# Four graph layers on one core: in the attention streams, VectorE weights the messages right behind its additions, and TensorE does the one-hot products ahead of the softmax products

## The chip, the cores and the metric

One core of a Trainium2 chip runs the whole program in one launch. The time is device microseconds of that core, as a median over runs. A profile is one execution recorded by the hardware profiler. The engines are TensorE (PE, with its weight loads as PEld), VectorE (DVE), ScalarE (ACT), GpSimd (POOL) and SyncE (SP, which here only issues DMAs); each has its own queue, which it works through in order, and they meet through semaphores.

## The reference, cut to what matters

Four message-passing layers over a graph of 6,250 nodes and 100,000 edges, sorted by destination; each is followed by a residual and a layer norm. The diff touches the last two, which are attention layers with four heads of 32 features:

```python
# layer 2
h = einsum('ni,hio->nho', x, W)
e = leaky_relu(e_src[src] + e_dst[dst])                 # per edge and head
e_max = maximum(segment_max(e, dst), 0)
exp_e = exp(e - e_max[dst])
alpha = exp_e / (segment_sum(exp_e, dst)[dst] + 1e-10)
out = segment_sum(alpha[..., None] * h[src], dst)
# layer 3
e_att = (nodes @ Ws + bs)[senders] + edges @ We + be
recv = (nodes @ Wr + br)[receivers]
logits = einsum('ehd,do->eho', mish(e_att + recv), attn_w) + attn_b
w = softmax of logits over the edges of one receiver
out = segment_sum(w * e_att, receivers)
```

## The kernel before

The 100,000 edges are padded to 98 groups of 1,024 edges (GT = 8 tiles of 128). Seven groups are a chunk; the softmax over destinations is worked out once for each of the 14 chunks, as a scan over the sorted edges with a running maximum and sum that is carried from chunk to chunk. `attention` (L1270) is called once for layer 2 and once for layer 3.

All engines run the same sequence of steps, `over_ring` (L102). In step p each engine works on several groups at once, each at another age: `p.group(k)` is the group that entered k steps ago, `p.chunk(k)` the chunk whose last group did so (it is there in one step of seven, else None). The ring has 14 slots (two chunks); the first turn and the tail are written out, the turns between are a hardware loop whose body is 14 steps.

What happens to a group, with its age in steps (layer 3; layer 2 is one step shorter before the softmax):

- age 0: GpSimd gathers the 1,024 source rows into `V[slot]` by eight indirect DMAs (L1377); it must first wait until the message of the group 14 back is weighted (`msg_ok`). SP loads the indices, the edge features `ef` and the places `rel`. VectorE writes the one-hot matrix of the destinations, `hotT` (`places`, L1592).
- age 1: TensorE expands the destinations' rows over the edges with `hotT`, and in layer 3 adds the edge product (L1450, L1452; in layer 2 only the four scores of each head, L1440).
- age 2: VectorE makes the scores (`edge_scores`, layer 2, L1547 and L1551) or the edge sum (`edge_sums`, layer 3, L1557), which ScalarE turns into mish in five passes (L1406 to L1414).
- age 3 (layer 3): VectorE makes the logits (`edge_logits`, L1563 to L1575).
- chunk ages `soft` to `soft + 3` (8 to 11 in layer 2, 9 to 12 in layer 3): the softmax, in pieces on VectorE: `run_max`, then `chain_max` and `shift`, then `run_sum` and `chain_sum`, then `share`. Between them stand small products and transposes on TensorE (L1460, L1465, L1469, L1482, L1486, L1487, L1493) and two exponentials on ScalarE (L1418, L1420).
- age `mix` (12 or 13): VectorE weights the rows, `weigh` (L1583), into the one message buffer `msg`; ScalarE makes a one-hot matrix `hot` of the edges' places in a window of nodes (L1398, L1401); TensorE multiplies the two, the one-hot products (L1476), into the one PSUM buffer `psA`.
- age `mix + 1`: VectorE adds the eight windows to the two accumulators, alternately, `add_windows` (L1538), after rescaling them at a chunk's first group (L1533).

The order in a step is written out by hand, for each engine by itself. VectorE: additions, scores or sum and logits, `chain_max`, `run_sum`, `share`, weighing, places, `run_max`, `shift`, `chain_sum`. TensorE: expansion, the transposes of the logits, the carried maximum (L1465), the ends of the sums (L1469), the one-hot products, the ends of the maxima (L1482), the scale and the carried sum, the transposes of the weights.

The weighing waits for the weights of its chunk and for the one-hot products of the group before, which read `msg`. The one-hot products wait for the message, for `hot`, and for the additions of the group before, which read `psA`.

Of the kernel before, what the change touches and what calls it, by code (L numbers as in the profile page):

```python
# [24 lines left out]
P = 128  # L25
N, E, F = 6250, 100000, 128
HEADS, HD = 4, 32
GT = 8
# [1241 lines left out]
def attention(nc, g, d, layer):  # L1270
# [6 lines left out]
    with ExitStack() as c:  # L1277
# [6 lines left out]
        soft, mix = (8, 12) if layer == 2 else (9, 13)  # L1284
# [5 lines left out]
        msg, hot, lr = sb("msg", [P, GE]), two("hot", [P, GE]), two("lr", [P, GT])  # L1290
# [13 lines left out]
        consts, cleared, go, hotT_ok, score_ok, lr_ok, away_ok, hot_ok, msg_ok, win_ok, added = (  # L1304
            sem(x) for x in ("consts", "cleared", "go", "hotT_ok", "score_ok", "lr_ok", "away_ok", "hot_ok", "msg_ok", "win_ok", "added"))
# [3 lines left out]
        win = g.psA  # L1309
# [24 lines left out]
        def adds_through(t):  # L1334

            return GT * (t.n + 1) + 2 * (t.chunk + 1)

        with nc.Block() as block:
# [84 lines left out]
            @block.tensor  # L1423
            def _(eng):
                eng.wait_ge(consts, 16 * len(loads))
                if layer == 2:
                    eng.wait_ge(tail_ok, 1)
                else:
                    eng.wait_ge(vec, 2)
                    eng.matmul(aw_ps, g.ones_row[:, :], aw[:, 0:HD], start=True, stop=True).then_inc(aw_ok, 1)  # L1430

                def step(p):
                    if layer == 2 and (t := p.group(1)) is not None:
                        block0 = load_ints(nc, PE, g.block0, t.n, NB - 1)
                        eng.wait_ge(hotT_ok, 2 * t.n + 2)
                        wait_ranked(eng, own_in, t)
                        wait_pos(eng, e_ok, t.n - 1)
                        for k in range(GT):
                            for b in range(2):
                                ins = eng.matmul(dst[t.pair][:, HEADS * k:HEADS * k + HEADS], hotT[t.pair][:, b, P * k:P * k + P],  # L1440
                                                 g.xe[:, :, :].rearrange("p b w -> p (b w)")[:, bass.ds(block0[k] * W + W * b + F, HEADS)],
                                                 start=(b == 0), stop=(b == 1))
                        ins.then_inc(ed_ok, 1)
                    if layer == 3 and (t := p.group(1)) is not None:
                        block0 = load_ints(nc, PE, g.block0, t.n, NB - 1)
                        eng.wait_ge(ef_in[t.pair], 16 * (t.half + 1))
                        eng.wait_ge(hotT_ok, 2 * t.n + 2)
                        wait_pos(eng, X_ok, t.n - 1)
                        for k in range(GT):
                            eng.matmul(Xp[t.pair][:, P * k:P * k + P], ef[t.pair][:, P * k:P * k + P], we[:, :], start=True, stop=False)  # L1450
                            for b in range(2):
                                ins = eng.matmul(Xp[t.pair][:, P * k:P * k + P], hotT[t.pair][:, b, P * k:P * k + P],  # L1452
                                                 g.recv[:, bass.ds(block0[k] * F + F * b, F)], start=False, stop=(b == 1))
                        ins.then_inc(sum_ps, 1)
                    if (k := p.chunk(soft)) is not None:

                        eng.wait_ge(score_ok, CG * (k.c + 1))
                        wait_pos(eng, soft_ok, SOFT_OPS * (k.c - 1) + 14)
                        for j in range(2):
                            ins = eng.transpose(logits[:, P * j:P * j + P], scores[k.side][:, j].rearrange("p q h -> p (q h)"), g.ident[:, :])  # L1460
                        ins.then_inc(logits_ps, 1)
                    if (k := p.chunk(soft + 1)) is not None:

                        eng.wait_ge(soft_ok, SOFT_OPS * k.c + 6)
                        eng.matmul(carried, e4[:, :], top[k.side][:, :], start=True, stop=True).then_inc(carry_ps, 1)  # L1465
                    if (k := p.chunk(soft + 2)) is not None:

                        eng.wait_ge(soft_ok, SOFT_OPS * k.c + 17)
                        eng.matmul(ends, hsel[:, :], spread[:, :, :].rearrange("s a q -> s (a q)"), start=True, stop=True).then_inc(ends_ps, 1)  # L1469
                    if (t := p.group(mix)) is not None:  # L1470
                        eng.wait_ge(msg_ok, t.n + 1)
                        eng.wait_ge(hot_ok, t.n + 1)
                        if (before := p.group(mix + 1)) is not None:
                            eng.wait_ge(added, adds_through(before))
                        for k in range(GT):
                            ins = eng.matmul(win[:, P * k:P * k + P], msg[:, P * k:P * k + P], hot[t.pair][:, P * k:P * k + P],  # L1476
                                             start=True, stop=True)
                        ins.then_inc(win_ok, 1)
                    if (k := p.chunk(soft)) is not None:

                        eng.wait_ge(soft_ok, SOFT_OPS * k.c + 3)
                        eng.matmul(ends, hsel[:, :], spread[:, :, :].rearrange("s a q -> s (a q)"), start=True, stop=True).then_inc(ends_ps, 1)  # L1482
                    if (k := p.chunk(soft + 2)) is not None:

                        eng.wait_ge(soft_ok, SOFT_OPS * k.c + 24)
                        eng.matmul(scale_ps, hx[:, :], scale, start=True, stop=True)  # L1486
                        eng.matmul(carried, e4[:, :], den[k.side][:, :], start=True, stop=True).then_inc(carry_ps, 1)  # L1487
                    if (k := p.chunk(soft + 3)) is not None:

                        eng.wait_ge(soft_ok, SOFT_OPS * k.c + 32)  # L1490
                        pairs = weights_ps[:, k.side].rearrange("p (q j) h -> p j q h", j=2)
                        for j in range(2):
                            ins = eng.transpose(pairs[:, j], alpha[:, P * j:P * j + P], g.ident[0:SR, 0:SR])  # L1493
                        ins.then_inc(alpha_ps, 1)
                over_ring(eng, step, mix)

            @block.vector
            def _(eng):
# [24 lines left out]
                def add_windows(p):  # L1523
                    if (t := p.group(mix + 1)) is not None:
                        rank0 = load_ints(nc, DVE, g.rank0, t.n, N)
                        so_far = adds_through(t) - GT
                        if t.j == 0:

                            eng.wait_ge(carry_ps, 2 * t.chunk + 2)
                            wait_pos(eng, added, so_far - 2)  # L1530
                            for sums in (g.acc, acc_b):
                                cols = bass.ds(rank0[0], 1)
                                eng.tensor_tensor(sums[:, cols], sums[:, cols], scale_ps, ALU.mult).then_inc(added, 1)  # L1533
                        eng.wait_ge(win_ok, t.n + 1)
                        for k in range(GT):
                            sums, cols = (g.acc, acc_b)[k % 2], bass.ds(rank0[k], P)
                            wait_pos(eng, added, so_far + k - 1)
                            eng.tensor_tensor(sums[:, cols], sums[:, cols], win[:, P * k:P * k + P], ALU.add).then_inc(added, 1)  # L1538
# [142 lines left out]

                def step(p):
                    add_windows(p)
                    if layer == 2:
                        edge_scores(p)
                    else:
                        edge_sums(p)
                        edge_logits(p)
                    if (k := p.chunk(soft + 1)) is not None:
                        chain_max(k)  # L1690
                    if (k := p.chunk(soft + 2)) is not None:
                        run_sum(k)
                    if (k := p.chunk(soft + 3)) is not None:
                        share(k)
                    weigh(p)
                    places(p)
                    if (k := p.chunk(soft)) is not None:
                        run_max(k)
                    if (k := p.chunk(soft + 1)) is not None:
                        shift(k)  # L1700
                    if (k := p.chunk(soft + 2)) is not None:
                        chain_sum(k)
# [101 lines left out]
```

## Time and profile before

| | |
|---|---|
| median of 3 runs | 6146.63 us (6140.89 to 6158.04) |
| profiled execution | 6151.53 us, span 6149.7 us |
| PE busy | 4215.2 us (69%) |
| DVE busy | 4103.9 us (67%) |
| POOL busy | 3942.3 us (64%) |
| ACT busy | 2916.0 us (47%) |
| mean granted TensorE clock | 0.741 of full speed |

Layer 2's first gather starts at 3440.4 us of the span and its last one at 4449.0; layer 3's at 4717.8 and 5924.2. "Busy" counts instructions; register loads, branches and semaphore waits are not counted. A wait is put down to the engine that released it last; "issue" is idle time for which the profile shows no releaser. A granted clock of 1.00 is TensorE's upper level (2.4 GHz), 0.50 the lower one.

### The profile page before, as it was taken

The page shows a single profiled execution, that of the slowest core. Times are in us where ns is not written, and L with a number is a line of the kernel's source. Part 1 is how long each engine was busy: PE and PEld are TensorE (multiplying, and loading weights), DVE is VectorE, ACT ScalarE, POOL GpSimd, SP SyncE. Part 2 cuts the span into 40 slices and gives each one's busy share as a digit, 9 for nine tenths or more (in the row PEclk, how much of TensorE's full clock was granted, in tenths as well). Part 3 has the DMA queues.
Part 4 walks back from the last instruction along what each step waited for, and adds up shares of the span by engine and source line. Part 5 has one row for each costly group of instructions (what it writes and reads, how often), then busy time and mean ns, then how long its engine had stood idle before and what let it go on. Part 6 is the DMA issues. An engine that isn't in the chain of part 4 may idle for free. (4 is left out here: it accounts for less than half of the span.)

```text
span 6149.7 us, 89108 instructions
## 1 busy us (share of the span) xinstructions
PE 4215.2 (69%) x22663; PEld 3451.4 (56%) x22664; DVE 4103.9 (67%) x7351; ACT 2916.0 (47%) x4702; POOL 3942.3 (64%) x3442
## 2 busy tenths in 40 slices
PE   5146666665688888888837489988844777777762
PEld 4123333334566666666625489988834676776651
DVE  9369999995455555555534156555555788888875
ACT  0068888882244444444411033333321676777761
POOL 0367777774388888888840777777704766666633
PEclk5578999896688888888855555556566888888875
DMA  0186666763255555555533233333302433333321
GB/s 10 23 247 216 215 215 215 219 215 97 78 92 92 92 93 96 92 92 95 92 68 84 74 85 85 86 90 86 76 15 77 130 112 108 110 109 109 110 57 42
DMA packets 562705, 660.62 MB, mean 107 GB/s; under 512 B 132735, under 2 KB 411296, under 8 KB 562336
## 3 DMA queue, kind: packets, MB, share of 16 engines
q1 hardware_dynamic: 325090, 394.91, 20.9%
q0 software_dynamic: 197568, 223.52, 19.9%
q10 hardware_dynamic: 39776, 38.80, 2.1%
q8 instruction: 143, 2.34, 0.2%
q14 instruction: 128, 1.05, 0.1%
HBM read 519.55 MB, written 137.37 MB: 107 GB/s over the span
## 5 line engine op out<-in xcount | busy, mean ns | idle before, releaser
L1195 POOL DMA_INDIRECT sums<-fs_total_b,fs_to_b x392 | 617.7, 1576 | 119.9 <-issue 97.6
L1195 POOL DMA_INDIRECT sums<-fs_total_a,fs_to_a x392 | 612.2, 1562 | 119.6 <-issue 92.7
L1377 POOL DMA_INDIRECT at_V<-table,at_idx_a x392 | 411.8, 1051 | 200.6 <-issue 109.1
L1538 DVE TENSOR_TENSOR acc<-acc,psA 128x128 f32 x784 | 226.3, 289 | 467.9 <-PE psA L1476 448.5
L467 POOL DMA_INDIRECT G_a<-in_x,idx_a x392 | 406.4, 1037 | 203.9 <-issue 129.4
L1377 POOL DMA_INDIRECT at_V<-table,at_idx_b x392 | 407.3, 1039 | 200.2 <-issue 141.9
L467 POOL DMA_INDIRECT G_b<-in_x,idx_b x392 | 414.5, 1057 | 123.7 <-issue 123.7
L1377 POOL DMA_INDIRECT at_V<-table_heads,at_idx_a x392 | 386.3, 986 | 119.4 <-issue 118.8
L1377 POOL DMA_INDIRECT at_V<-table_heads,at_idx_b x392 | 384.6, 981 | 119.4 <-issue 117.3
L1476 PE MATMUL psA<-at_hot_a,at_msg 128*128 128x128 f32 x1568 | 335.6, 401 | 164.0 <-DVE at_msg L1583 163.6
L1155 DVE TENSOR_TENSOR fs_away<-fs_away,fs_first 128x8 f32<-128x8 f32 x98 | 16.4, 167 | 604.4 <-DMA sums<-fs_total_a,fs_to_a 302.6
L1476 PE MATMUL psA<-at_hot_b,at_msg 128*128 128x128 f32 x1568 | 326.1, 392 | 134.0 <-DVE at_msg L1583 131.0
L1476 PEld LDWEIGHTS psA<-at_hot_a,at_msg 128*128 128x128 f32 x1568 | 312.6, 305 | 178.1 <-issue 132.5
L1476 PEld LDWEIGHTS psA<-at_hot_b,at_msg 128*128 128x128 f32 x1568 | 302.7, 296 | 149.8 <-issue 116.2
L1440 PE MATMUL psC<-xe,at_hotT_a 128*128 x1568 | 274.8, 312 | 76.5 <-DVE at_hotT_a L1592 76.0
L1440 PEld LDWEIGHTS psC<-xe,at_hotT_a 128*128 128x128 f32 x1568 | 275.7, 276 | 78.8 <-issue 78.0
L1398 ACT ACTIVATE at_hot_a<-iota_row,at_lr_a 128x128 f32<-128x128 f32 x784 | 239.7, 388 | 120.8 <-PE psA L1476 118.9
L1440 PE MATMUL psC<-xe,at_hotT_b 128*128 x1568 | 279.6, 315 | 25.2 <-DVE at_hotT_b L1592 11.5
L1440 PEld LDWEIGHTS psC<-xe,at_hotT_b 128*128 128x128 f32 x1568 | 279.9, 280 | 29.0 <-issue 28.5
L1398 ACT ACTIVATE at_hot_b<-iota_row,at_lr_b 128x128 f32<-128x128 f32 x784 | 239.7, 388 | 104.5 <-PE psA L1476 102.6
L1247 PE MATMUL psA<-fs_f_a,fs_wf 21*128 21x512 f32 x196 | 153.0, 920 | 171.9 <-DVE fs_soft_b L1161 162.3
L1452 PE MATMUL psD<-recv,at_hotT_b 128*128 x1568 | 260.1, 292 | 0.0
(436 smaller groups left out, 12406.1 us busy)
## 6 DMA issues: line engine op xcount, KB each, us to landing
dist_a<-in_ew SPq DMA_DIRECT2D x49, 512.0 KB
dist_b<-in_ew SPq DMA_DIRECT2D x49, 512.0 KB
ef_a<-in_ef SPq DMA_DIRECT2D x49, 512.0 KB
ef_b<-in_ef SPq DMA_DIRECT2D x49, 512.0 KB
rows<-rows_sb_a SPq DMA_DIRECT2D x49, 512.0 KB
rows<-rows_sb_b SPq DMA_DIRECT2D x49, 512.0 KB
fs_row_a<-in_src SPq DMA_DIRECT2D x49, 512.0 KB
fs_row_b<-in_src SPq DMA_DIRECT2D x49, 512.0 KB
```

Of the source, the lines that this page charges most:

```text
L467: pool.indirect_dma_start(rows[t.slot][:, k * width:(k + 1) * width], None, table, bass.IndirectOffsetOnAxis(ap=idx[t.slot][:, k:k + 1], a ...
L1155: eng.tensor_tensor(away[:, :], away[:, :], first[:, :], ALU.mult).then_inc(first_ok, 1)
L1195: pool.indirect_dma_start(d["sums"][k % NA], bass.IndirectOffsetOnAxis(ap=to[t.slot][:, k:k + 1], axis=0), total[t.slot][:, P * k:P * k + ...
L1247: ins = eng.matmul(psum_half(z, h), wf1[:, :], f20[t.slot][:, 512 * h:512 * h + 512], start=True, stop=True)
L1377: pool.indirect_dma_start(V[t.slot][:, k * W:(k + 1) * W], None, table, bass.IndirectOffsetOnAxis(ap=idx[t.pair][:, k:k + 1], axis=0)).the ...
L1398: ins = eng.activation(hot[t.pair][:, P * k:P * k + P], g.iota_row[:, :], ACT.Square, bias=lr[t.pair][:, k:k + 1], scale=-1.0)
L1440: ins = eng.matmul(dst[t.pair][:, HEADS * k:HEADS * k + HEADS], hotT[t.pair][:, b, P * k:P * k + P], g.xe[:, :, :].rearrange("p b w -> p ( ...
L1452: ins = eng.matmul(Xp[t.pair][:, P * k:P * k + P], hotT[t.pair][:, b, P * k:P * k + P], g.recv[:, bass.ds(block0[k] * F + F * b, F)], star ...
L1476: ins = eng.matmul(win[:, P * k:P * k + P], msg[:, P * k:P * k + P], hot[t.pair][:, P * k:P * k + P], start=True, stop=True)
L1538: eng.tensor_tensor(sums[:, cols], sums[:, cols], win[:, P * k:P * k + P], ALU.add).then_inc(added, 1)
```

## The change

On VectorE, `weigh(p)` moves from behind `share` to right behind `add_windows(p)`, ahead of the scores or the edge sum. On TensorE the block of the one-hot products moves up, from behind the ends of the sums to right behind the expansion, ahead of the transposes of the logits, the carried maximum and the ends of the sums. No instruction, buffer or wait is added or taken away.

```diff
             def step(p):   # TensorE
                     ... expansion
-                    if (k := p.chunk(soft)) is not None:
-                        ... transposes of the logits
-                    if (k := p.chunk(soft + 1)) is not None:
-                        ... carried maximum
-                    if (k := p.chunk(soft + 2)) is not None:
-                        ... ends of the sums
                     if (t := p.group(mix)) is not None:
                         eng.wait_ge(msg_ok, t.n + 1)
                         eng.wait_ge(hot_ok, t.n + 1)
                         ... one-hot products
                         ins.then_inc(win_ok, 1)
+                    if (k := p.chunk(soft)) is not None:
+
+                        eng.wait_ge(score_ok, CG * (k.c + 1))
+                        wait_pos(eng, soft_ok, SOFT_OPS * (k.c - 1) + 14)
+                        for j in range(2):
+                            ins = eng.transpose(logits[:, P * j:P * j + P], scores[k.side][:, j].rearrange("p q h -> p (q h)"), g.ident[:, :])
+                        ins.then_inc(logits_ps, 1)
+                    if (k := p.chunk(soft + 1)) is not None:
+
+                        eng.wait_ge(soft_ok, SOFT_OPS * k.c + 6)
+                        eng.matmul(carried, e4[:, :], top[k.side][:, :], start=True, stop=True).then_inc(carry_ps, 1)
+                    if (k := p.chunk(soft + 2)) is not None:
+
+                        eng.wait_ge(soft_ok, SOFT_OPS * k.c + 17)
+                        eng.matmul(ends, hsel[:, :], spread[:, :, :].rearrange("s a q -> s (a q)"), start=True, stop=True).then_inc(ends_ps, 1)
                     if (k := p.chunk(soft)) is not None:
                         ... ends of the maxima, and the rest as before
@@
                 def step(p):   # VectorE
                     add_windows(p)
+                    weigh(p)
                     if layer == 2:
                         edge_scores(p)
                     else:
@@
                     if (k := p.chunk(soft + 3)) is not None:
                         share(k)
-                    weigh(p)
                     places(p)
```

## Rows read from the trace of the kernel before

**Rows 1.** Stretches: length, busy us (instructions) by engine, granted clock, DMA share, GB/s.
```profile
3600.00:4400.00 800.00, 722.09 (x3898) 705.12 (x3898) 480.36 (x1392) 293.90 (x803) 610.63 (x622) 0.59 0.36 86
4852.26:5926.96 1074.70, 784.17 (x5545) 752.75 (x5544) 901.73 (x1754) 765.82 (x1285) 716.01 (x681) 0.85 0.38 110
...
```
**Rows 2.** Waits of VectorE and GpSimd, 4852.26 to 5926.96: us, times, longest.
```profile
DVE acc L1538 <- PE psA L1476: 119.2, 64, 2.9
DVE acc L1533 <- issue: 16.1, 5, 3.6
DVE acc L1538 <- issue: 13.9, 15, 2.6
...
DVE at_V L1557 <- DMA at_V<-table,at_idx_a: 1.1, 1, 1.1
...
POOL at_V L1377 <- DVE at_msg L1583: 134.2, 58, 5.8
```
**Rows 3.** Waits of GpSimd and VectorE in layer 2, 3600 to 4400.
```profile
POOL at_V L1377 <- issue: 187.4, 615, 0.3
POOL at_V L1377 <- DVE at_msg L1583: 0.9, 3, 0.3
...
DVE at_e L1547 <- DMA at_V<-table_heads,at_idx_a: 43.3, 26, 3.3
DVE at_e L1547 <- DMA at_V<-table_heads,at_idx_b: 33.2, 22, 2.8
```
**Rows 4.** VectorE in order of time, one step: start, length, line, operation, [idle before].
```profile
5305.52 1.22 DVE L1557 TENSOR_TENSOR at_V<-psD,at_V 128x1024 f32<-128x1024 f32 x1
...
5310.56 1.21 DVE L1583 TENSOR_TENSOR at_msg<-at_V,psB 128x1024 f32<-128x1024 f32 x1
...
5311.69 1.41 DVE L1592 TENSOR_SCALAR at_hotT_b<-at_rel_b,iota_col 128x1024 f32<-128x1024 bf16 x2
...
5314.30 0.29 DVE L1538 TENSOR_TENSOR acc<-acc,psA 128x128 f32 x1 [1.20 <-PE psA L1476]
...
5315.97 1.22 DVE L1557 TENSOR_TENSOR at_V<-psC,at_V 128x1024 f32<-128x1024 f32 x1
```
**Rows 5.** TensorE in order of time: products, one expansion, two blocks at the lower clock, transposes.
```profile
5311.96 2.05 PE L1476 MATMUL psA<-at_hot_a,at_msg 128*128 128x128 f32 x16 [2.76 <-DVE at_msg L1583]
...
5335.83 0.26 PE L1482 MATMUL psB<-at_spread,at_hsel 112*4 112x56 f32 x2 [0.59 <-DVE at_spread L1606]
5336.80 0.46 PE L1450 MATMUL psD<-at_we,at_ef_b 128*128 128x128 f32 x2 [0.71 <-issue]
...
5341.79 0.61 PE L1452 MATMUL psD<-recv,at_hotT_b 128*128 x4
...
5345.59 3.78 PE L1476 MATMUL psA<-at_hot_b,at_msg 128*128 128x128 f32 x16 [1.23 <-DVE at_msg L1583]
...
5364.83 1.06 PE L1452 MATMUL psD<-recv,at_hotT_b 128*128 x4
...
5366.11 1.06 PE L1452 MATMUL psD<-recv,at_hotT_b 128*128 x4
...
5379.73 0.58 PE L1493 MATMUL psB<-ident,at_alpha 112*128 112x112 f32 x2
```
**Rows 6.** GpSimd in order of time, in layer 3: issues of gathers.
```profile
5018.03 1.37 POOL L1377 DMA_INDIRECT at_V<-table,at_idx_b  x1 [5.82 <-issue]
...
5401.66 1.36 POOL L1377 DMA_INDIRECT at_V<-table,at_idx_b  x1 [2.61 <-DVE at_msg L1583]
5403.33 0.94 POOL L1377 DMA_INDIRECT at_V<-table,at_idx_b  x1 [0.30 <-issue]
5404.58 0.94 POOL L1377 DMA_INDIRECT at_V<-table,at_idx_b  x1 [0.30 <-issue]
```
**Rows 7.** VectorE's wait for the one-hot products in layer 3's drain (5926.96 to 6038.4), then in layer 2's (4440 to 4532).
```profile
DVE acc L1538 <- PE psA L1476: 46.6, 14, 4.0
...
DVE acc L1538 <- PE psA L1476: 38.8, 11, 5.6
```

More of the change, by code:

```diff
@@ L1454, in step @@
                         ins.then_inc(sum_ps, 1)
+                    if (t := p.group(mix)) is not None:
+                        eng.wait_ge(msg_ok, t.n + 1)
+                        eng.wait_ge(hot_ok, t.n + 1)
+                        if (before := p.group(mix + 1)) is not None:
+                            eng.wait_ge(added, adds_through(before))
+                        for k in range(GT):
+                            ins = eng.matmul(win[:, P * k:P * k + P], msg[:, P * k:P * k + P], hot[t.pair][:, P * k:P * k + P],
+                                             start=True, stop=True)
+                        ins.then_inc(win_ok, 1)
                     if (k := p.chunk(soft)) is not None:
@@ L1469, in step @@
                         eng.matmul(ends, hsel[:, :], spread[:, :, :].rearrange("s a q -> s (a q)"), start=True, stop=True).then_inc(ends_ps, 1)
[L1470 to L1478, printed above, removed]
                     if (k := p.chunk(soft)) is not None:
```

## The prediction

> **What bounds the kernel now.** I read the page's forty slices first, then the busy times by stage, then the waits of the two stages that the diff touches, and last single steps in order of time. The diff touches both attention layers and nothing else, and they have different limits.
>
> Layer 2: GpSimd is the bound. Over 800 us in the middle of that stage it waited for nothing but its own issue: 615 gaps of 0.3 us, and 0.9 us for weighed messages in all [rows 3]. VectorE is busy 480 of those 800 us [rows 1] and waits for gathered rows 43.3 and 33.2 us [rows 3]: it stands behind the gathers. An earlier message can't make these gathers faster.
>
> Layer 3: the body (from the first rescaling of the accumulators, at 4852.26, to the one at 5926.96, twelve chunks of seven groups, 89.6 us each) is VectorE's. It is busy 902 of 1074.7 us, and GpSimd now waits for it, 134.2 us in 58 waits for the message that frees a slot [rows 1, 2]. VectorE's own idle time there is mostly one wait: the first addition of a step waits for TensorE's one-hot products, 119.2 us in 64 waits; 13.9 us more stand before the same line with no releaser shown, and they lie behind products too [rows 2].
>
> One step shows why [rows 4]: from the start of the edge sum to the start of the weighing 5.04 us, weighing 1.13 us to the next start, the places 1.41 us, then 1.20 us idle until the products end, then eight additions in 1.67 us. The products start when the message is done and take 2.05 us at the upper clock, 3.78 us at the lower [rows 5]; only the 1.41 us of the places cover them. Where softmax work follows the places, it covers more, so the wait is not in every step.
>
> **The change part by part.**
>
> 1. VectorE's weighing moves from behind sum, logits and softmax pieces to right behind the additions. No instruction is added or removed; the 1.13 us stay on VectorE's path. The message exists 5.04 us earlier in its step (more in steps with softmax pieces). Behind it now lie 5.04 + 1.41 = 6.45 us of VectorE's work, where 1.41 us lay before. The products want at most 3.78 us plus the wait for TensorE itself, so the idle 119.2 + 13.9 = 133.1 us of the body go: 1074.7 - 133.1 = 941.6 us, 78.5 us for each chunk. Bounds: nothing goes (0), all goes (133.1). I take all, and charge what comes instead in parts 3 and 4.
>
> What is late next? A step without softmax work then lasts 5.04 + 1.13 + 1.41 + 1.67 = 9.25 us on VectorE. TensorE in it needs 0.71 us between works, 5.6 us for the expansion with the edge product (first start 5336.80 to last end 5342.40) and 2.05 us for the one-hot products [rows 5]: 8.4 us at the upper clock. It fits with 0.9 us to spare.
>
> 2. The edge sum starts 1.13 us later after the additions, and ScalarE's mish starts from it. ScalarE is busy 765.8 us in the body [rows 1], 9.1 us for each of the 84 groups, against 941.6 / 84 = 11.2 us of VectorE. I cost this at nothing; it is covered by 2.1 us a group. If the cover were gone, the price would be the 1.13 us in 84 groups, 95 us. The weighing of a chunk's first group also waits for the transposed weights. They wait for the last softmax piece of the step before; between that piece and the weighing stand the places and the additions, 3.1 us, against 0.58 us of transposes [rows 4, 5]: nothing.
>
> 3. TensorE's one-hot products go ahead of three softmax products. The instructions are the same, but what is queued behind the products now waits for them: the carried maximum, for which VectorE's shift piece waits, and the ends, for which its chain of sums waits. The worst place is the step of the carried maximum, since TensorE can begin its expansion only after the run of maxima, which ends VectorE's step before. From there it needs 1.0 us to the expansion (5335.83 to 5336.80), 5.6 us for it and 2.05 us for the products, 8.7 us at the upper clock [rows 5]. VectorE has 1.67 + 1.13 + 5.04 = 7.8 us before the chain of maxima, and that chain and the places (1.41 us) after it, 9.2 us at the least, until the shift piece asks [rows 4]: no wait. At the lower clock eight blocks at a pitch of 1.28 us and 3.78 us of products make 15.0 us, and VectorE waits some 5.8 us [rows 5]. Bounds: 0 and 5.8 us a chunk, 0 and 70 us in the body. The granted clock is 0.85 there [rows 1], and closing gaps on TensorE should not lower it; I take 1 us a chunk, 12 us, near the lower end, because the expansion of this very step stands at the upper clock in the rows.
>
> 4. GpSimd. Its gather of a group waits for the weighing fourteen groups back, which comes earlier: a gain, if anything. Its own pace is 1.25 us an issue, and 1.36 instead of 0.94 us for an issue that meets VectorE's places, once a group; 5.82 instead of 0.30 us once a turn of two chunks [rows 6]. A chunk is 56 x 1.25 + 7 x 0.42 + 2.8 = 75.7 us, under 78.5 + 1. So VectorE stays the bound, by 4 us in 79. The cover is thin, and a rival below.
>
> The Trainium skill, page "SBUF — State Buffer", section "Who interferes with whom", says that a VectorE instruction in a two-port mode and GpSimd shut each other out for the whole instruction. That bears on the places. The trace shows a stretch of 0.42 us, less than the 1.41 us that the pair of them would block by this rule [rows 4, 6].
>
> 5. The 16.1 us before the rescaling with no releaser, five times, up to 3.6 us [rows 2], stand where the ring's loop returns (GpSimd has its 5.82 us of the same kind once a turn [rows 6]). I leave them in: the order of work doesn't touch them. The page "Runtime: NRT & Kernel Launch" of the Trainium skill, section "Instruction fetch mechanics", says that a taken branch out of the fetched window stalls the engine, which agrees with this reading. Were they a wait for TensorE instead, the gain would be 16 us more.
>
> 6. SP's loads of edges and places wait for TensorE's expansion, which stays first in its step; the waits of VectorE in the body name no such load [rows 2]. I cost them at nothing; a load that came late would be paid in full.
>
> 7. The drains, where no gathers follow. In layer 3's last 111.4 us the additions wait 46.6 us in 14 steps [rows 7]. The last seven have only the weighing ahead of the products, before and after: 7 x 4.0 = 28 us at the longest wait stay. 18.6 us are in the first seven; of these, two steps keep a wait of about 3.8 us, since the softmax piece now waits for products of low clock: I take 11 us gained (bounds 0 and 19). Layer 2's drain has 38.8 us in 11 waits; six of about 4 us stay, and the first hangs on the last gather: 5 us gained (bounds 0 and 10). In layer 2's middle the same softmax delays exist, but VectorE's 76 us of waiting for gathers absorb them: 0.
>
> **Sum.** Body 133.1 - 12 = 121, drains 11 + 5: 137 us. The profiled execution took 6151.5 us (span 6149.7); 6151.5 - 137 = 6014.5 us. The median of the runs shown is 4.9 us below it: 6010 us.
>
> **Rivals.**
>
> - *Softmax products late.* The step of part 3 always meets the lower clock: 70 us back instead of 12. Gain 133 - 70 + 16 = 79 us, 6068 us. For: that step's own one-hot products took 3.78 us [rows 5]. Against: the gaps of TensorE that precede them shrink.
> - *GpSimd becomes the bound.* If the places block GpSimd for their full 1.41 us, a chunk is 56 x 1.25 + 7 x 1.41 + 2.8 = 82.7 us: body 992 us, gain 82.5 + 16 = 98 us, 6048 us. For: the 4 us of cover. Against: the 0.42 us in the row. The rule of the Trainium skill's page "SBUF — State Buffer" would give the same, if it held to the full.
> - *The wait only moves.* Another of VectorE's inputs (an edge sum's rows, a load, mish) ends as late as the products did: about 6147 us. For: GpSimd, ScalarE and TensorE are each busy within about a fifth of VectorE's time [rows 1]. Against: no such wait above 1.1 us is in the body now.
> - *Slower.* TensorE stays at the lower clock through the body, as it mostly does in layer 2 (0.59 [rows 1]). Then a step is 0.7 + 10.2 + 3.78 = 14.7 us of TensorE, a chunk 102.9 us against 89.6: 12 x 13.3 = 160 us lost, 16 gained in the drains, 6291 us. A step at the upper clock is 8.4 us, a chunk 58.8; so it decides from the point where some 70% of the steps are low, (89.6 - 58.8) / (102.9 - 58.8); a granted clock of 0.85 means about 30% of the time now. Against: the expansion of layer 3 has full-width operands and gets denser.
>
> **How the numbers follow.** Forecast 0.66, softmax products late 0.14, GpSimd 0.10, only moves 0.05, slower 0.05. A measurement of this kernel tells 0.3%, 18 us, from no change. The first three are all faster by more: 0.90; same 0.05; slower 0.05. The range: 5988 us with everything gained (133 + 19 + 7) to 6078 us, somewhat above the late softmax products; only the last two cases and a part of the tails lie outside. The forecast's own range is 5990 to 6045.
>
> **What would show it.** In the changed profile, chunks of layer 3 at 79 to 80 us instead of 89.6; VectorE's wait for the one-hot products near zero in the body and unchanged at about 4 us in the last seven steps; new waits, if any, before the shift piece (line of the picked carry) and the chain of sums; GpSimd waiting for messages far less, perhaps not at all; layer 2's pace unchanged, with GpSimd waiting for nothing. The forecast is wrong if VectorE waits for gathered rows instead (GpSimd bound), if its waits before the shift piece pass 3 us a chunk, or if TensorE's granted clock in the body falls below 0.8.

## The result, and the profile after

The changed kernel takes 6109.1 us (median of 5 runs, 6101.56 to 6121.09) against 6146.6 us: 0.994 of the time before, interval 0.9921 to 0.9959. The forecast was 6010 us, and the range ended at 6078. It is faster, but by 0.6% instead of 2.2%.

The profiled execution took 6101.56 us (span 6099.8), 50.0 us less than that of before. From the starts of the first gathers, the rescalings (L1533) and the sum of the two accumulators that ends a layer (L1705) in VectorE's and GpSimd's order of time, stage by stage:

| | before, us | after, us | difference |
|---|---|---|---|
| up to layer 2's first gather (not touched) | 3440.4 | 3431.7 | -8.7 |
| layer 2, first gather to first rescaling | 119.0 | 117.8 | -1.2 |
| layer 2, body (12 chunks) | 866.2 | 918.4 | **+52.3** |
| layer 2, drain | 108.8 | 113.1 | +4.2 |
| between the layers | 183.4 | 181.8 | -1.6 |
| layer 3, first gather to first rescaling | 134.5 | 138.0 | +3.5 |
| layer 3, body (12 chunks) | 1074.7 | 982.9 | **-91.8** |
| layer 3, drain | 111.4 | 104.6 | -6.8 |

Layer 3 gained most of what was forecast for it. Layer 2, for which nothing was forecast in its middle, lost more than half of that again. First the stretches of after (columns as in [rows 1]): layer 2's body, layer 3's body.

```profile
3549.49:4467.93 918.44, 842.08 (x4194) 821.35 (x4193) 517.87 (x1501) 315.67 (x865) 685.13 (x694) 0.56 0.34 83
4900.75:5883.66 982.91, 742.71 (x5545) 712.46 (x5544) 901.88 (x1754) 766.21 (x1285) 699.18 (x683) 0.87 0.41 120
```

And layer 2's body of before, in the same columns:

```profile
3559.44:4425.59 866.15, 781.40 (x4202) 762.91 (x4201) 518.40 (x1501) 316.97 (x865) 661.09 (x674) 0.59 0.36 86
```

**Layer 3.** Waits of after in the body, VectorE's and then GpSimd's; they answer to [rows 2].

```profile
DVE acc L1538 <- issue: 30.2, 37, 1.0
DVE acc L1533 <- issue: 19.0, 5, 4.2
DVE at_picked L1628 <- PE psB L1474: 2.8, 6, 0.5
...
DVE acc L1538 <- PE psA L1461: 1.9, 6, 0.4
...
POOL at_V L1377 <- DMA at_idx_b<-in_srcG: 25.3, 11, 4.8
POOL at_V L1377 <- DVE at_msg L1583: 24.7, 17, 2.3
POOL at_V L1377 <- DMA at_idx_a<-in_srcG: 21.3, 9, 5.4
```

The wait for the one-hot products, 119.2 us, is 1.9 us. The chunk fell from 89.6 to 81.9 us, and VectorE's busy time is the same to 0.2 us: all of the 92 us was idle time. The wait before the picked carry, which the forecast priced at 12 us, is 2.8 us. But the wait with no releaser before the first addition did not go: 13.9 us in 15 waits became 30.2 us in 37. And GpSimd, which waits less for messages, now waits 46.6 us for the loads of its indices, where it waited 2.7 us before.

In the drain the wait of [rows 7], 46.6 us in 14, is 27.8 us in 8; three waits for softmax products, of 3.2, 3.2 and 2.7 us, are new.

**Layer 2.** Waits of after in the body, VectorE's, GpSimd's, TensorE's:

```profile
DVE acc L1538 <- PE psA L1461: 190.8, 46, 8.6
DVE at_picked L1628 <- PE psB L1474: 63.1, 12, 6.0
DVE at_both L1598 <- PE psB L1469: 50.2, 12, 5.9
DVE acc L1538 <- issue: 28.5, 37, 0.9
DVE at_e L1547 <- DMA at_V<-table_heads,at_idx_a: 14.3, 4, 5.3
DVE at_den_a L1610 <- PE psB L1478: 13.6, 6, 2.3
DVE at_den_b L1610 <- PE psB L1478: 13.0, 6, 2.2
DVE at_e L1547 <- DMA at_V<-table_heads,at_idx_b: 10.9, 3, 4.8
...
POOL at_V L1377 <- DVE at_msg L1583: 21.2, 12, 3.6
...
PE psC L1440 <- issue: 24.7, 28, 2.7
PE psB L1482 <- DVE at_spread L1606: 20.1, 12, 1.7
PE psB L1486 <- DVE at_small L1664: 13.2, 12, 1.1
```

The same of before:

```profile
DVE acc L1538 <- PE psA L1476: 233.1, 84, 8.1
DVE at_e L1547 <- DMA at_V<-table_heads,at_idx_a: 51.4, 29, 3.3
DVE at_e L1547 <- DMA at_V<-table_heads,at_idx_b: 37.7, 25, 2.8
DVE at_both L1598 <- PE psB L1460: 4.6, 4, 2.4
...
DVE at_picked L1628 <- PE psB L1465: 2.8, 3, 1.9
...
PE psA L1476 <- DVE at_msg L1583: 44.9, 33, 4.3
```

Read the releasers. Before, VectorE also waited 89.1 us for gathered rows: GpSimd ended last, and TensorE itself stood 44.9 us for messages, so it had time to spare. After, the waits for rows are 25.2 us; VectorE waits three times a chunk for softmax products (63.1 + 50.2 + 26.6 = 139.9 us, before 7.4 us in the two lines that show), GpSimd waits for VectorE, and TensorE waits 0.2 us for messages. The bound went from GpSimd to TensorE. One place in order of time shows how (start, length, line, [idle before]), TensorE's rows, then VectorE's:

```profile
4038.92 3.78 PE L1461 MATMUL psA<-at_hot_b,at_msg 128*128 128x128 f32 x16
4042.49 0.63 PE L1469 MATMUL psB<-ident,at_scores_b 128*112 128x128 f32 x2
4044.80 0.35 PE L1482 MATMUL psB<-at_spread,at_hsel 112*4 112x56 f32 x2 [1.68 <-DVE at_spread L1606]
4045.99 6.98 PE L1440 MATMUL psC<-xe,at_hotT_b 128*128 x32 [0.84 <-issue]
4052.83 3.76 PE L1461 MATMUL psA<-at_hot_a,at_msg 128*128 128x128 f32 x16
4056.53 0.62 PE L1474 MATMUL psB<-at_top_b,at_e 4*112 4x58 f32 x2
...
4043.23 0.69 DVE L1598 TENSOR_TENSOR_SCAN at_both<-at_masks,psB 112x256 f32<-112x256 bf16 x1 [2.82 <-PE psB L1469]
...
4044.53 0.22 DVE L1606 TENSOR_TENSOR at_spread<-at_qsel,at_both 112x56 f32<-112x56 f32 x1
4045.61 0.29 DVE L1538 TENSOR_TENSOR acc<-acc,psA 128x128 f32 x1 [0.85 <-issue]
...
4057.19 0.22 DVE L1628 TENSOR_TENSOR at_picked<-psB,at_sel 112x58 f32<-112x58 f32 x1 [6.02 <-PE psB L1474]
```

The transposes of the logits start only when the products have been issued. VectorE, done with all else, stands 2.82 us for them; its run of maxima follows; TensorE, with nothing left to put between, stands 1.68 us for its end, then 0.84 us more, and its next two works take 6.98 + 3.76 us, over which VectorE stands 6.02 us for the carried maximum. Before, the products lay between the transposes and the ends of the maxima, and covered the run.

TensorE's busy time in the body grew by 60.7 us, and its idle time fell by 8.4 (84.8 to 76.4): together the 52.3. The growth is in one line, the expansion (columns: busy us and mean ns, idle before). After:

```profile
L1440 PE MATMUL psC<-xe,at_hotT_b 128*128 x1338 | 271.8, 340 | 18.2 <-issue 16.0 <-DVE at_hotT_b L1592 2.1
L1440 PE MATMUL psC<-xe,at_hotT_a 128*128 x1344 | 247.7, 321 | 11.7 <-issue 8.8 <-DVE at_hotT_a L1592 3.0
```

Before:

```profile
L1440 PE MATMUL psC<-xe,at_hotT_b 128*128 x1344 | 230.9, 308 | 11.9 <-issue 9.1 <-DVE at_e L1547 2.7
L1440 PE MATMUL psC<-xe,at_hotT_a 128*128 x1344 | 226.0, 305 | 0.0
```

519.5 against 456.9 us for the same work: more expansions ran at the lower level (mean granted clock 0.56 against 0.59). That one line is larger than the whole loss. So the profile alone leaves two readings, a queue order that uses up TensorE's slack, or a lower clock that makes it the bound. The experiments go on from there.

### The profile page after: what moved, and what is told of

Read it like the earlier page. It is cut to its first block and busy times, and to the rows that moved or that the text cites. A ratio compares the mean times of both kernels' runs of the same rounds, so it can differ in the third digit from the quotient of the medians.

```text
span 6099.8 us, 89108 instructions
## 1 busy us (share of the span) xinstructions
PE 4233.6 (69%) x22663; PEld 3467.4 (57%) x22664; DVE 4104.5 (67%) x7351; ACT 2913.5 (48%) x4702; POOL 3929.0 (64%) x3442
## 5 line engine op out<-in xcount | busy, mean ns | idle before, releaser
L1440 PE MATMUL psC<-xe,at_hotT_a 128*128 x1568 | 296.5, 326 | 87.5 <-DVE at_hotT_a L1592 78.2
L1440 PEld LDWEIGHTS psC<-xe,at_hotT_a 128*128 128x128 f32 x1568 | 296.6, 295 | 90.9 <-issue 90.3
L1440 PE MATMUL psC<-xe,at_hotT_b 128*128 x1568 | 321.7, 342 | 32.1 <-issue 16.0
L1440 PEld LDWEIGHTS psC<-xe,at_hotT_b 128*128 128x128 f32 x1568 | 321.0, 317 | 37.4 <-issue 36.8
L1461 PE MATMUL psA<-at_hot_b,at_msg 128*128 128x128 f32 x1568 | 289.4, 361 | 60.8 <-ACT at_hot_b L1401 32.7
L1461 PE MATMUL psA<-at_hot_a,at_msg 128*128 128x128 f32 x1568 | 288.6, 360 | 46.8 <-DVE at_msg L1583 30.2
L1461 PEld LDWEIGHTS psA<-at_hot_b,at_msg 128*128 128x128 f32 x1568 | 272.1, 270 | 65.7 <-DVE at_msg L1583 43.3
L1461 PEld LDWEIGHTS psA<-at_hot_a,at_msg 128*128 128x128 f32 x1568 | 271.9, 269 | 51.2 <-DVE at_msg L1583 32.8
L1452 PE MATMUL psD<-recv,at_hotT_b 128*128 x1568 | 274.2, 304 | 0.0
L1452 PE MATMUL psC<-recv,at_hotT_a 128*128 x1568 | 273.4, 304 | 0.0
```

## The experiments

Ratios are against the kernel before, run beside them; "us a chunk" is the mean of a body's twelve chunks (before: 72.2 in layer 2, 89.6 in layer 3; after: 76.5 and 81.9).

**Each half alone.** `e1_vector_only` leaves TensorE's order as before:

```diff
 def step(p):   # TensorE
     ... expansion, transposes of the logits, carried maximum, ends of the sums
+    ... one-hot products (back behind the ends of the sums)
 def step(p):   # VectorE
     add_windows(p)
     weigh(p)
```

> The weighing goes right behind the additions; TensorE keeps its order of before. Theory A (TensorE's new order costs layer 2: its softmax products now stand behind 3.8 us of one-hot products, at the lower clock): layer 2 is back at the pace of before, 72 to 73 us a chunk in place of 76.5, and layer 3 keeps most of its gain, 82 to 84 us a chunk; 6050 to 6065 us. Theory B (the earlier weighing delays the scores and the places, and by them TensorE's expansion in layer 2): layer 2 stays at 76 to 77 us a chunk; about 6100 us.

6096.68 us, ratio 0.9886 (0.9869 to 0.9902). Layer 3 takes 83.7 us a chunk with 50.4 us of waits for the products; layer 2 takes 73.4, and VectorE waits there 175 us for gathered rows: it is behind GpSimd as before. The time is above the 6065 us expected at most; before, on that chip, took 6162.76 us, 16 more than above. Layer 2's body:

```profile
3567.67:4448.35 880.68, 799.79 (x4211) 778.30 (x4210) 522.59 (x1502) 316.99 (x865) 676.07 (x672) 0.58 0.32 85
```

It is 14.5 us longer than before, and GpSimd's own issues are 15.0 us longer (676.1 against 661.1), with the same pauses of 0.3 us between them. The issues that overlap VectorE's places took 1.21 us in the mean, before 1.08; all others took 0.95 us in both. The longest one, GpSimd's row and then VectorE's:

```profile
4219.30 2.48 POOL L1377 DMA_INDIRECT at_V<-table_heads,at_idx_b  x1 [0.30 <-issue]
4219.55 1.41 DVE L1592 TENSOR_SCALAR at_hotT_a<-at_rel_a,iota_col 128x1024 f32<-128x1024 bf16 x2
```

So the earlier weighing has a price of its own in layer 2: by these rows it moves the places to where they hold up GpSimd's issues longer.

`e2_tensor_only` leaves VectorE's order as before:

```diff
 def step(p):   # VectorE
     add_windows(p)
-    weigh(p)
     ... scores or sums, chain_max, run_sum, share
+    weigh(p)
     places(p)
```

> TensorE's new order alone; VectorE weights late, as before. Theory A: layer 2 at 76 us a chunk or more, since the softmax products stand behind the one-hot products and these now wait for a later message; layer 3 slower than before for the same reason, some 3 to 4 us for each of two pieces a chunk: 95 us a chunk in place of 89.6; 6200 to 6300 us. Theory B: layer 2 at 72 us a chunk, layer 3 not slower than before; about 6147 us.

6296.07 us, ratio 1.0212 (1.0195 to 1.0229). Layer 3 takes 94.1 us a chunk, layer 2 77.8. The new order of TensorE costs in both layers by itself: the softmax products stand behind products that wait for a late message. With the early message it gains in layer 3 (83.7 to 81.9) and still costs in layer 2 (73.4 to 76.5). So in layer 2 14.5 of the 52.3 us come with VectorE's half alone, through GpSimd's issues, and the rest comes with TensorE's half.

**Both halves, in layer 3 only.**

```diff
-    ... one-hot products / weigh(p) at the new place
+    if layer == 3:
+        ... one-hot products / weigh(p) at the new place
     ...
+    if layer == 2:
+        ... one-hot products / weigh(p) at the old place
```

> Both edits in layer 3 only; layer 2 runs the order of before. If the two layers are independent (theories A and B alike): layer 2 at 72.2, layer 3 at 81.9 us a chunk, the loss of 55 us in layer 2 goes: 6050 to 6060 us. Rival: the loss in layer 2 isn't from the order there but from a lower granted clock in that run; then layer 2 stays at 76 us a chunk: about 6105 us.

6070.06 us, ratio 0.9851 (0.9835 to 0.9868): layer 2 at 72.0 us a chunk, layer 3 at 82.1. So the changed kernel's loss is all in layer 2, and the two layers do not depend on each other.

**Less work for TensorE in layer 2.** `e4_half_products` leaves out four of the eight one-hot products of each of layer 2's groups:

```diff
-for k in range(GT):
+for k in range(0, GT, 2 if layer == 2 else 1):
```

> The changed kernel, in which layer 2 computes only four of the eight one-hot products of a group. Theory A (TensorE's expansion and products, 6.8 and 3.76 us at the lower clock, fill the 10.3 us that GpSimd needs for a group, and VectorE waits for them): with 1.9 us less in each step layer 2 falls to 72 to 73 us a chunk, and the waits before the shift piece, the run of maxima and the chain of sums fall from 127 us to under 80. Theory B (VectorE's order delays the expansion): layer 2 stays above 75 us a chunk.

6053.79 us, one run (before on that chip 6162.76). Layer 2:

```profile
3560.07:4438.23 878.16, 782.94 (x3528) 747.37 (x3527) 522.51 (x1501) 316.39 (x865) 673.25 (x673) 0.50 0.32 84
```

73.2 us a chunk, with the order of after, at a granted clock of 0.50, the lower level throughout. VectorE's waits for softmax products fell from 139.9 to 11.6 us, and GpSimd's issues, 673.3 us, with their pauses fill the body again. So TensorE's work was the bound, and the lower level alone does not cost time where TensorE has time to spare.

**Which softmax product?** `e6_carried_first` puts layer 2's carried maximum back ahead of the products, since its wait (63.1 us) is the largest of the new ones:

```diff
     ... expansion
+    if layer == 2:
+        ... carried maximum
     ... one-hot products
     ... transposes of the logits
-    ... carried maximum
+    if layer == 3:
+        ... carried maximum
```

> The changed kernel with one of the three softmax products of layer 2, the carried maximum, back ahead of the one-hot products. Theory A: VectorE's wait before the shift piece (63 us of layer 2's twelve chunks) falls under 5 us, the waits before the run of maxima (50 us) and the chain of sums (27 us) stay within 10 us, and GpSimd's slack takes up more of the rest: layer 2 at 73.5 to 75 us a chunk in place of 76.5, some 20 to 35 us less than the changed kernel. Rival: TensorE is full there at the lower clock, so the wait only moves to the additions: the one-hot products come as much later as the carried maximum earlier, and layer 2 stays at 76 to 77 us a chunk.

6111.48 us, ratio 0.9946 (0.9931 to 0.9961): nothing gained. Layer 2 takes 76.9 us a chunk. The wait for the carried maximum fell to 28.8 us, and that for the one-hot products rose from 190.8 to 245.4. The wait moved and did not go, as the rival had it: VectorE meets a backlog of TensorE wherever it next needs a product. The clock moved too, to 0.53 from 0.56: TensorE was idle 56.1 us instead of 76.4, but its expansions took 543.0 us instead of 519.5.

`e7_round_trips` puts the transposes and the ends of the sums ahead of the products instead, `e8_transposes_first` the transposes alone:

```diff
     ... expansion
+    if layer == 2:
+        ... transposes of the logits
+        ... ends of the sums          (e7_round_trips only)
     ... one-hot products
-    ... transposes of the logits
+    if layer == 3:
+        ... transposes of the logits
```

> The changed kernel; in layer 2 the transposes of the logits and the ends of the sums go back ahead of the one-hot products, the carried maximum stays behind them. Theory E (TensorE is full in layer 2, and what it lost is its own idle time: with the one-hot products ahead, nothing lies between a softmax product and the next one that waits for VectorE's answer to it, 20.1 us before the ends of the maxima, 13.2 us before the scale and 15.6 us more before expansions whose register reads now show): both round trips are covered by one-hot products again, layer 2 falls from 76.5 to 72.5 to 73.5 us a chunk although the carried maximum, with the longest wait of VectorE (63 us), is still behind; 6060 to 6080 us. Rival A (VectorE's waits for softmax products are the loss): the 63 us stay, layer 2 at 75 us a chunk or more.

6060.11 us, ratio 0.9858 (0.9842 to 0.9875); layer 2 at 72.7 us a chunk.

> As e7_round_trips, but only the transposes of the logits go back ahead of the one-hot products in layer 2. Theory E: the 20.1 us before the ends of the maxima go and a part of the register reads with them, the 13.2 us before the scale stay; layer 2 at 74 to 75 us a chunk, between the changed kernel and e7_round_trips. Rival A: no more than what VectorE's wait before the run of maxima (50 us) is worth, and as with the carried maximum nothing comes of it: 76 to 77 us a chunk.

6061.89 us, ratio 0.9855 (0.9839 to 0.9871), more than was expected of it: one step of seven on TensorE, two instructions moved, and layer 2 is at 72.5 us a chunk. Its body:

```profile
3561.85:4432.42 870.57, 795.50 (x4214) 773.20 (x4213) 526.03 (x1502) 316.31 (x865) 666.06 (x672) 0.60 0.36 86
```

And the groups of its TensorE there, where the expansion takes 470.3 us (after: 519.5), and the transposes (L1460) wait 18.3 us for scores, which is TensorE's slack again:

```profile
L1440 PE MATMUL psC<-xe,at_hotT_b 128*128 x1344 | 245.2, 319 | 16.4 <-issue 11.1 <-DVE at_hotT_b L1599 5.1
L1440 PE MATMUL psC<-xe,at_hotT_a 128*128 x1344 | 225.1, 304 | 8.3 <-DVE at_hotT_a L1599 4.9 <-issue 3.2
...
L1460 PE MATMUL psB<-ident,at_scores_a 128*112 128x128 f32 x12 | 4.0, 438 | 11.1 <-DVE at_scores_a L1558 11.1
L1460 PE MATMUL psB<-ident,at_scores_b 128*112 128x128 f32 x12 | 4.0, 436 | 7.2 <-DVE at_scores_b L1558 7.2
```

With the cover between the transposes and the ends of the maxima back, 47.9 of the 52.3 us are back, and GpSimd is the bound again (its issues, 666.1 us, with their pauses fill the body). So the place of the transposes is the cause. The path is less direct than theory E has it: TensorE's idle time in the body hardly changed (76.4 to 75.1 us, now waits for scores and for `hot`, which it can afford), and 46.6 of the 47.9 us are busy time, for more expansions ran at the upper level. The 28.5 us with no releaser before VectorE's additions are no cause here: 25.9 us of the kind stand in `e8_transposes_first` too. The ends of the sums behind the products cost nothing that shows (72.7 against 72.5).

**Order or clock?** Chunks with the same granted clock tell it in part. One chunk of layer 2 at 0.52, of after and of before:

```profile
4391.61:4467.93 76.32, 71.98 (x342) 70.29 (x341) 43.07 (x126) 26.39 (x73) 56.01 (x56) 0.52 0.34 81
```
```profile
3776.38:3849.35 72.97, 70.21 (x340) 68.92 (x340) 43.26 (x126) 26.40 (x72) 55.91 (x57) 0.52 0.36 86
```

At one granted clock, and with nearly the same number of matmuls in the window, the order of after takes 3.4 us more (its other chunk at 0.52, 76.7 us, 3.7 more); the mean loss of a chunk is 4.4. All chunks agree: those of before took 70.9 to 73.2 us at 0.52 to 0.64, whatever their clock; those of after took 75.8 to 79.9 us at 0.50 to 0.59, and only its first two, at 0.66 and 0.62, took 73.4 and 72.7. The clock goes with the order as well: in layer 2's body it was 0.53 to 0.57 in the three runs with all transposes behind the products and the work unchanged (after, `e2_tensor_only`, `e6_carried_first`), and 0.58 to 0.60 in the six with the transposes ahead of them (before, `e1_vector_only`, `e3_layer3_only`, `e5_ranks_early`, `e7_round_trips`, `e8_transposes_first`).

`e9_filler` then tried the other side, more work for TensorE, to see what the clock does. It adds one matmul a tile, whose result nothing uses, to layer 2's expansion:

```diff
+eng.matmul(g.psD[:, 0:F], g.ident[:, :], g.xe[:, 0, 0:F], start=True, stop=True)
```

> The changed kernel with one more matmul in each of the eight tiles of layer 2's expansion (128x128, fp32, its result is used by nothing), so TensorE has more work of a denser kind and everything else stays. Theory order: layer 2's loss is TensorE's backlog behind the one-hot products, and the lower granted clock (0.56 against 0.59) only follows from it. Then more work makes the backlog longer: over 77 us a chunk against 76.5, granted clock in layer 2 below 0.65, VectorE's waits before the picked carry and the logits together over 113 us. Rival clock: the loss comes from the granted clock itself, and denser work raises it. Then the granted clock of layer 2's body is 0.70 or more and a chunk takes 73.5 us or less, in spite of the work added. Layer 3 stays at 82 us a chunk under both.

6208.28 us, one run (before on that chip 6146.6). Layer 2's body takes 85.6 us a chunk:

```profile
3552.80:4580.33 1027.53, 966.67 (x5566) 950.91 (x5565) 516.94 (x1501) 315.71 (x865) 680.72 (x694) 0.65 0.32 75
```

The clock rose to 0.65, where the first theory had expected less than that, and the waits before the picked carry and the logits rose to 103.5 + 56.4 = 159.9 us. The rival's 73.5 us did not come, but nor did its condition: the clock did not reach 0.70. That TensorE is the bound holds; between order and clock this run does not decide. Why the expansions run at the lower level more often in one order than in the other stays open; no run here sets the clock by itself.

**The idle time that stayed in layer 3.** The 30.2 us stand in 36 of 37 cases at one place: the step before ended in a softmax piece (in layer 2's rows above, L1606 and then 0.85 us with no releaser). There VectorE reads the eight rank registers that the additions need as addresses; the trace has one such read in each of the 84 steps, 0.60 us long:

```profile
L473 DVEq TENSOR_LOAD <-rank x84: 591/598/611, 4910.9 to 5882.5; - x84
```

Behind the 1.41 us of the places the reads stay hidden; behind a piece of 0.2 us they do not. `e5_ranks_early` is `e3_layer3_only` with layer 3's reads ahead of the last softmax pieces, and the additions at the end of the step:

```diff
 def step(p):   # VectorE, layer 3
-    add_windows(p)                     (its first line: rank0 = load_ints(...))
     weigh(p)
     edge_sums(p)
     ... logits, chain_max, run_sum, share
     places(p)
+    rank0 = ranks(p, mix)
     ... run_max, shift, chain_sum
+    add_windows(p, mix, rank0)
```

> Both edits in layer 3 only, as in e3_layer3_only, and there VectorE reads the ranks of its additions into registers ahead of the last softmax pieces of a step instead of right before the additions (the additions close a step instead of opening the next; the order of the engine's work is the same). Theory C (the 30 us of idle time without a releaser, 37 times 0.8 us before the additions of layer 3, are these register reads, which show only behind a step that ends with a softmax piece): that idle time falls under 5 us, layer 3 goes from 82 to about 79.7 us a chunk, 25 to 30 us less than e3_layer3_only. Rival D (it is the latency of the waits between the last softmax piece and the additions): layer 3 stays at 82 us a chunk, no difference.

6026.6 us (6024.42 to 6031.05), ratio 0.9807 (0.9793 to 0.982), below before and after by their ratios. Layer 3's body:

```profile
4850.65:5810.02 959.37, 734.40 (x5560) 704.45 (x5558) 901.68 (x1754) 765.49 (x1285) 706.49 (x683) 0.89 0.42 123
```

VectorE's waits in it:

```profile
DVE at_msg L1592 <- issue: 17.5, 5, 4.0
DVE at_picked L1637 <- PE psB L1478: 7.4, 8, 1.3
...
DVE acc L1547 <- issue: 1.7, 8, 0.2
```

79.9 us a chunk; the wait before the additions is 1.7 us (the line numbers are nine higher there). Against `e3_layer3_only` 25.9 us of the body went, so these were the register reads. The order of VectorE's other work is the same in both.

## Why the prediction was wrong

The forecast for the profiled execution was 6014.5 us and it took 6101.56: 87.1 us.

- **The step that failed** is the last sentence of part 7: "In layer 2's middle the same softmax delays exist, but VectorE's 76 us of waiting for gathers absorb them: 0." It cost 52.3 us. The delays were 139.9 us of VectorE's waits, more than 76 us could absorb; and they were priced on VectorE alone. That VectorE stands behind the gathers was right; that TensorE stands just behind GpSimd was in the rows and was not used: 722 of 800 us busy at a clock of 0.59 [rows 1]. A group at the lower level is 6.98 + 3.76 = 10.7 us of TensorE, 75.2 us for seven, against 72.2 us a chunk of GpSimd. Part 3 asked only when VectorE needs each product, and only in layer 3; it did not ask what TensorE has left to do while VectorE works out the next piece. The runs put 47.9 of the 52.3 us down to the transposes behind the products (`e8_transposes_first`); why the expansions then ran at the lower level more often stays open. The sentence on layer 2 under *What bounds the kernel now*, that an earlier message can't make the gathers faster, missed that moving the weighing can make them slower: 14.5 us in `e1_vector_only`. The rival *Slower* had the mechanism (TensorE as the bound at the lower level), but in layer 3, where it did not come.
- **Part 1** was right for the 119.2 us: 1.9 are left. It was mis-sized by the 13.9 us with no releaser, put down to products too. In 14 of the 15 cases, 11.2 us, they stood behind a softmax piece and were register reads, and they grew to 30.2 us as the wait for the products, which had hidden the reads, went: the term was off by 30.2 us, some 2.5 us a chunk, which is most of 81.9 against the forecast 79.5.
- **Part 3** for layer 3 was mis-sized the other way: 2.8 us instead of 12. The clock held (0.87), and the new order even gains there (`e1_vector_only`).
- **Part 2** held: no new wait for mish or for the transposed weights stands in layer 3's body.
- **Part 4** held in its result: GpSimd waits for messages 24.7 us instead of 134.2 and does not bound layer 3. Its reading of the stretch did not. The issue of 1.36 us at 5401.66 met only the last 0.55 us of the places (5400.80 to 5402.21), so 0.42 us is no measure of what a whole pair blocks; in `e1_vector_only` an issue that met the whole pair took 2.48 us, 1.54 more than the 0.94. That issue agrees with the rule of the Trainium skill, page "SBUF — State Buffer", section "Who interferes with whom". Another that met as much of the places, in layer 2 of before, took 1.47 us, so single issues go both ways. What the floor of 82.7 us a chunk had wrong is that every group pays the full 1.41 us: after takes 81.9 and `e5_ranks_early` 79.9, and the 153 issues of after's layer 3 that overlap the places took 1.18 us in the mean.
- **Part 5** held: the wait where the loop returns is 19.0 us in 5 waits, and it moves with the first instruction of the step (17.5 us before the weighing in `e5_ranks_early`). A stall of the engine at a taken branch, as the page "Runtime: NRT & Kernel Launch" of the Trainium skill, section "Instruction fetch mechanics", describes it, would look like this; no run here shows the fetch itself.
- **Part 6** held nearly: VectorE waited 1.0 us for the loads of places. It did not name the loads of indices, which stand in SP's queue behind the others: GpSimd waited 46.6 us for them. VectorE's waits for gathered rows came to 4.2 us, where 1.1 us stood.
- **Part 7**, drains: layer 3's gained 6.8 us, not 11, layer 2's lost 4.2 us instead of gaining 5: the softmax products are late in both, 9.1 us and (one wait each of 4.0, 3.6 and 3.6 us) 11.2 us.

The range's lower end counts 7 us for layer 2's drain where part 7 gives a bound of 10; this changes nothing here.

In the sum: 52.3 (layer 2's body) + 29.2 (layer 3's, 91.8 instead of 121) + 13.4 (drains) + 2.3 (first chunks) - 10.3 (stages that the diff does not touch) = 86.9 us.

## What to carry to other kernels

Price a move of an engine's queue in every stage that runs the code, against each engine that stands close behind the bound, and at the clock that the rows of that stage show: slack of the waiting engine is no cover if the engine it waits for has none. In an in-order queue, a large independent block between two halves of a round trip to another engine is what hides the trip; put it ahead of both and nothing covers the trip (in layer 2 here, 47.9 us for two transposes). An idle time with no releaser belongs to its place, not to its neighbour: look at what precedes it in each case before counting it with another wait.

## What was not expected of the hardware

- The read of eight registers on VectorE (one record of 0.60 us) shows as 0.6 to 1.0 us of idle time in front of the addition that uses them when the instruction ahead is short, and not at all behind 1.41 us of work; read earlier, it costs next to nothing (30.2 to 1.7 us).
- An issue of a gather on GpSimd takes 0.94 us by itself and took up to 2.48 us beside the two instructions of VectorE's places (1.41 us). In `e1_vector_only` this made layer 2's body 14.5 us longer, and no wait of GpSimd shows it: the time stands in its issues.
- TensorE's busy share of layer 2's body and its granted clock did not go together: 90% busy and 0.59 before, 92% and 0.56 after, 94% and 0.53 in `e6_carried_first`, 94% and 0.65 in `e9_filler`, 89% and 0.50 in `e4_half_products`. No run here shows why.
